# Eight convolution layers with attention over their history: the outer taps' products in three rounded passes, their weights streamed, and four history rows fewer

## The chip, the cores and the metric

The kernel runs on one core of a Trainium2 chip. The metric is the time of one execution on the device in microseconds, lower is better. The engines are called PE (TensorE), DVE (VectorE), ACT (ScalarE), POOL (GpSimd) and SP (SyncE, which here only starts transfers) in the profile.

## The reference

An input of 32 images, 128 channels, 28 x 28, goes through 8 layers. Cut to what matters:

```python
for idx in range(8):
    x = relu(conv3x3(x, conv_w[idx]) + conv_b[idx])       # 128 -> 128 channels, 'SAME'
    nh, nc = dsu(x.mean((-2, -1)), ht, ct)                # a small gated cell
    if idx != 0:
        k = k * dsu(k, nh[0], nc[0])                      # state of image 0 drives all images
        v = v * dsu(v.mean((-2, -1)), nh[0], nc[0])[..., None, None]
    q = x.mean((-2, -1))
    w = softmax(q . k / sqrt(128))                        # over the earlier layers
    x = x + sum_t w[t] * v[t];  k, v = append(q), append(x)
```

All values are float32. The output is x after the last layer. Image 0 leads: its hidden state scales keys and values of every image in every layer, so no other image can go through a layer much before image 0.

## The kernel before

**The task.** One task is one layer of one image. A 3 x 3 convolution with columns split in even and odd ones is written as four products, each of three matmuls (one for each row of taps) over 392 or 378 columns: two "middle" products of the sums and differences of even and odd columns (`mid_terms`), and two "end" products (`end_terms`) for the outer taps. The sum of the middle products is collected in one PSUM bank; the seed on DVE (L931) writes `first_product` minus that sum in the second bank of the pair, and the end products are added to the two banks. Then comes relu over both, on ACT.

**Split operands.** Operands are float32 or float32r, a rounded type of the same size that takes less time in a matmul. The middle products are made of three passes over rounded operands: rounded weight by rounded term, remainder of the weight by rounded term, rounded weight by remainder of the term (`w_hi`, `w_lo`, `mid_hi`, `mid_lo`). ACT rounds the terms (`round_middle`, L738), POOL subtracts to get the remainders (`rest`, L1123, two halves of 392). The end products are single passes in plain float32; their weights (`end_weight`, 384 KB for a layer) are streamed from DRAM for each task into a ring of `W_RING` = 3 tiles.

**The slots.** `plan()` gives each task a slot number. The tasks of one image stand at least 5 slots apart (6 for image 0, `LEAD_GAP`), in between run other images. A task can only be placed when a row of the history `hist_all` is free for its output; there are `HIST` = 33 rows, of which `SCRATCH_ROWS` = 7 are used as working space for the weights until slot 24 (`SCRATCH_FREE`). Where no task can be placed the slot stays empty. Every engine runs `step(slot)` for all slots, in an order written out by hand, and waits on semaphores.

**Who does what in a slot**, for the task `cur` of the slot, `prev` of the slot before, `near` of the one after, `coming` of the one after that, `behind` of two slots before, `behind3` of three:

- PE: scores of `behind`; first middle product of `cur` (`begin`, waits for the rounded middle terms and their first remainder); joint cell matmuls in every fourth slot; even and odd end product of `prev` (`even_end` waits for the seed; `odd_end` signals `conv_done`); second middle product of `cur` (`middle_sum`, waits for ACT's copy of the first one, and signals `sum_done`).
- DVE: the seed of `prev` (waits for `sum_done`); the rest of the attention sum of `behind3`, in place in its history row (L998, all operands in SBUF); maximum of the scores of `behind`; `form_end(near)` (L958); softmax factors of `behind`; the first `head` steps of its attention sum, which go from and mostly to the PSUM banks (L998 too); `form_middle(coming)` (L951, L952).
- ACT: exponentials of `behind`; `copy_first(cur)` (L803); tanh of the joint cells; `round_middle(near)`; relu of `prev` (L835) and its query; `form_edges(near)` (L823); in the slot ahead of a joint update the copies for it.
- POOL: the cells of image 0 and of the joint updates (one joint update serves the tasks of four slots); then the two remainders of `near`'s middle terms, which wait until DVE has the factors of `behind` (semaphore `link`), so that they lie beside its steps in the banks.
- SP: loads of x, stores, and `stream` of the end weights.

While the first slots run, the weights of the later layers are prepared, three rounds to a layer, one for each row of taps: PE transposes, ACT gathers in `staged`, DVE combines, ACT rounds (`round_weights`), DVE subtracts (`rest_weights`), and SP stores `staged` in DRAM as `end_weights`.

## Time and profile before

| | us |
|---|---|
| median of 3 runs | 2188.42 (2184.02 to 2188.48) |
| profiled execution | 2185.77 |
| its span, first to last instruction | 2183.9 |
| PE busy | 2039.6 (93%) |
| DVE busy | 1743.6 (80%) |
| ACT busy | 946.4 (43%) |
| POOL busy | 721.1 (33%) |

The chain that ended last is followed back from the last instruction to what released it: 83% of it lies on PE, 9% on DVE. TensorE's clock is granted by the chip; the mean over the run was 0.973 of the full 2.4 GHz, and in the page's 40 equal slices it is below nine tenths only in the sixth and seventh (273 to 382 us), where slots are empty and PE waits, and in the last.

### The profile page before, as it was taken

To read this page: it belongs to the slowest core of one execution; us is meant where nothing else is said; L and a number is where in the kernel's file an instruction comes from. 1 tells how busy PE (TensorE), PEld (TensorE's weight loads), DVE (VectorE), ACT (ScalarE), POOL (GpSimd) and SP (SyncE) were. 2 spreads that over 40 slices of the span, in tenths; PEclk is the share of its full clock that TensorE was granted. 3 is DMA by queue.
4 is the path that set the end of the run, shared out by engine and by line. 5 is a ranking of instruction groups with operands and counts; after the bars stand their busy time and mean duration, and the time that the engine had idled before them with its cause. 6 is when DMAs were issued, how large, how long until landed. Compare 5 with 4: busy or idle time off the path is not lost.

```text
span 2183.9 us, 30626 instructions
## 1 busy us (share of the span) xinstructions
PE 2039.6 (93%) x9179; PEld 1545.5 (71%) x9179; DVE 1743.6 (80%) x3131; ACT 946.4 (43%) x2987; POOL 721.1 (33%) x1298
## 2 busy tenths in 40 slices
PE   8999947899999999999999999999999999999985
PEld 7777735667777777777777777777777777777754
DVE  5667635989877888889888888888888887788998
ACT  4554412334434444444444444444444444444332
POOL 2333312233333333333333333333333333333331
PEclk9999967999999999999999999999999999999998
DMA  5331101112212212222211221222112221111110
GB/s 170 89 93 59 37 22 37 44 52 66 64 61 66 66 52 66 66 66 66 66 58 56 69 61 64 66 66 66 59 59 66 66 73 59 51 59 52 51 51 37
DMA packets 49556, 136.33 MB, mean 62 GB/s; under 512 B 6314, under 2 KB 6388, under 8 KB 49396
## 3 DMA queue, kind: packets, MB, share of 16 engines
q1 hardware_dynamic: 49396, 134.38, 19.7%
q8 instruction: 78, 1.28, 0.2%
q14 instruction: 82, 0.67, 0.1%
HBM read 118.37 MB, written 15.99 MB: 62 GB/s over the span
## 4 chain that ended last, share of the span: by engine, by line
PE 83%; DVE 9%; issue 3%; POOL 2%; ACT 2%; DMA 0%; ACTq 0%; DVEq 0%; SPq 0%; POOLq 0%
PE banks L550 77%; DVE hist_all L998 5%; PE banks L596 3%; PE banks L651 2%; PE banks L639 1%; DVE banks L931 1%; DVE mid_terms L951 1%; DVE banks L998 1%; POOL mid_lo L1123 1%; PE banks L623 0%; DVE mid_terms L952 0%; ACT banks L835 0%; POOL state L1114 0%; POOL state L1116 0%; ACT first_product L803 0%
## 5 line engine op out<-in xcount | busy, mean ns | idle before, releaser
L550 PE MATMUL banks<-end_terms,end_weight 128*128 128x378 f32 (+1 forms) x3072 | 1043.0, 489 | 4.8 <-DVE banks L931 4.0
L1123 POOL TENSOR_TENSOR mid_lo<-mid_terms,mid_hi 128x392 fp32r<-128x392 f32 x512 | 541.7, 1079 | 951.2 <-ACT mid_hi L738 894.0
L550 PEld LDWEIGHTS banks<-end_terms,end_weight 128*128 128x128 f32 x3072 | 575.5, 191 | 352.2 <-issue 15.1
L550 PE MATMUL banks<-mid_hi,w_hi 128*128 128x378 f32 (+1 forms) x1536 | 617.9, 402 | 49.8 <-POOL mid_lo L1123 33.4
L550 PE MATMUL banks<-mid_lo,w_hi 128*128 128x378 f32 (+1 forms) x1536 | 525.5, 342 | 0.0
L550 PE MATMUL banks<-mid_hi,w_lo 128*128 128x378 f32 (+1 forms) x1536 | 524.7, 342 | 0.0
L931 DVE TENSOR_TENSOR banks<-first_product,banks 128x392 f32<-128x392 f32 x256 | 145.6, 569 | 304.4 <-PE banks L550 302.4
L998 DVE SCALAR_TENSOR_TENSOR hist_all<-hist_all,factors 128x784 f32<-128x784 f32 x351 | 379.3, 1081 | 7.2
L835 ACT ACTIVATE banks<-banks,conv_bias 128x784 f32<-128x784 f32 x217 | 192.5, 887 | 403.8 <-PE banks L550 403.8
L550 PEld LDWEIGHTS banks<-mid_hi,w_hi 128*128 128x128 f32 x1536 | 295.2, 192 | 90.7 <-issue 27.3
L998 DVE SCALAR_TENSOR_TENSOR banks<-hist_all,factors,banks 128x784 f32<-128x784 f32 x328 | 340.0, 1037 | 6.1
L550 PEld LDWEIGHTS banks<-mid_hi,w_lo 128*128 128x128 f32 x1536 | 295.5, 192 | 29.2
L550 PEld LDWEIGHTS banks<-mid_lo,w_hi 128*128 128x128 f32 x1536 | 294.8, 192 | 0.0
L808 ACT ACTIVATE weights<-banks,neg_max 128x5 f32<-128x5 f32 (+6 forms) x224 | 58.8, 263 | 447.1 <-DVE neg_max L973 447.1
L998 DVE SCALAR_TENSOR_TENSOR hist_all<-hist_all,factors,banks 128x784 f32<-128x784 f32 x217 | 223.6, 1030 | 6.6
L738 ACT ACTIVATE mid_hi<-mid_terms 128x784 fp32r<-128x784 f32 x256 | 218.2, 852 | 19.3 <-DVE mid_terms L952 16.0
L958 DVE TENSOR_TENSOR end_terms<-hist_all 128x728 f32<-128x728 f32 x224 | 204.8, 914 | 1.0 <-PE banks L550 1.0
L803 ACT ACTIVATE first_product<-banks 128x392 f32<-128x392 f32 x256 | 126.3, 493 | 169.6 <-PE banks L550 166.7
L951 DVE TENSOR_TENSOR mid_terms<-hist_all 128x392 f32<-128x392 f32 x224 | 161.8, 722 | 2.4 <-POOL mid_lo L1123 2.2
L952 DVE TENSOR_TENSOR mid_terms<-hist_all 128x392 f32<-128x392 f32 x224 | 154.2, 689 | 0.0
L596 PEld LDWEIGHTS banks<-state,query_wide 128*128 128x128 f32 x448 | 68.1, 189 | 110.5 <-issue 108.3
L1096 POOL TENSOR_TENSOR taken<-joint_gates 128x72 f32<-128x72 f32 (+17 forms) x63 | 21.2, 336 | 355.7 <-ACT joint_gates L791 355.7
(88 smaller groups left out, 1276.9 us busy)
## 6 DMA issues: line engine op xcount, KB each, us to landing
end_weight<-end_weights SPq DMA_DIRECT2D x256, 384.0 KB, 3.0
x_in<-in_x SPq DMA_DIRECT2D x32, 392.0 KB, 3.6
out<-hist_all SPq DMA_DIRECT2D x32, 392.0 KB, 4.0
hist_all<-in_L_conv_conv_w SPq DMA_DIRECT2D x8, 576.0 KB, 4.4
end_weights<-hist_all SPq DMA_DIRECT2D x8, 384.0 KB, 4.4
hist_all<-in_L_conv_ih_w SPq DMA_DIRECT2D x1, 48.0 KB
hist_all<-in_L_conv_hh_w SPq DMA_DIRECT2D x1, 48.0 KB
hist_all<-in_L_conv_conv_b SPq DMA_DIRECT2D x1, 4.0 KB
```

What stands on the lines that cost most here:

```text
L550: mm = nc.tensor.matmul(bank[:, o0 * HALF:o1 * HALF], w[:, 3 * (m % 2) + row, :], terms[:, m % 2, (o0 + row - 1) * HALF:(o1 + row - 1) * H ...
L596: nc.tensor.matmul(score_ps[:, 0:t.layer], query_wide[:, t.attending % 2, :], state[:, t.image, 0, 0:t.layer], start=True, stop=True).then ...
L738: nc.scalar.activation(mid_hi[t.n % 2][:, :, :], mid_terms[t.n % 2][:, :, :], ACT.Copy).then_inc(mid_rounded, 1)
L803: nc.scalar.activation(first_product[:, :], sum_bank(t), ACT.Copy, scale=2.0).then_inc(first_copied, 1)
L808: nc.scalar.activation(weights[:, b, 0:l], score_ps[:, 0:l], ACT.Exp, bias=neg_max[:, b, :], accum_out=weights[:, b, l:l + 1]).then_inc(ex ...
L835: nc.scalar.activation(dst, both_banks(t), ACT.Relu, bias=conv_bias[:, l:l + 1], accum_out=state[:, t.image, 0, l:l + 1]).then_inc(relu_do ...
L931: nc.vector.tensor_tensor(diff_bank(t), first_product[:, :], sum_bank(t), ALU.subtract).then_inc(seeded, 1)
L951: nc.vector.tensor_tensor(rows[:, 0], even, odd, ALU.add)
L952: nc.vector.tensor_tensor(rows[:, 1], odd, even, ALU.subtract).then_inc(mid_formed, 1)
L958: nc.vector.tensor_tensor(view(end_terms[t.n % DEPTH][:, :, :], 0, [[PLANE + 1, 2], [HALF, H], [1, HALF - 1]]), view(both, 1, [[PLANE - 1, ...
L998: ins = nc.vector.scalar_tensor_tensor(dst, planes(layer_of(t, u)), factors[:, b, u:u + 1], acc, ALU.mult, ALU.add)
L1123: nc.gpsimd.tensor_tensor(mid_lo[t.n % 2][:, m, :], mid_terms[t.n % 2][:, m, :], mid_hi[t.n % 2][:, m, :].bitcast(f32), ALU.subtract).then ...
```

## The change

The end products are split like the middle ones.

- Weights: `staged` gets, behind the six raw blocks, six rounded ones and six remainders (`round_weights` and `rest_weights` have one more instruction each). SP stores these twelve blocks (768 KB for a layer) once the remainders are ready, and streams them for each task into a ring of 2 tiles in place of 3, one slot later than before. The scratch grows to 11 rows.
- Terms: ACT rounds the end terms in one instruction of 784 (`round_end`), behind `form_edges` at the end of its slot. POOL subtracts, in two halves of 392 (`rest_of_end`), at the start of the slot of the task itself, once `sum_done` of the task before has come; that is also what the seed waits for.
- PE: `even_end` waits for the new signals and each end product is nine matmuls over float32r operands in place of three over float32.
- Space: `HIST` falls from 33 to 29 rows, `end_terms` from 3 to 2 tiles, `end_hi` and `end_lo` have 2 each.

```diff
-HIST = 33
-SCRATCH_ROWS = 7
+HIST = 29
+SCRATCH_ROWS = 11
-W_RING = 3
+W_RING = 2
...
             def store_weights(l):
-                sp.wait_ge(w_gathered, 3 * (l + 1))
-                sp.dma_start(end_weights[l], staged[:, l % 2].rearrange("p k o -> p (k o)")).then_inc(
+                sp.wait_ge(w_ready, 3 * (l + 1))
+                sp.dma_start(end_weights[l], staged[:, l % 2, 6:18].rearrange("p k o -> p (k o)")).then_inc(
                     w_stored[l % 2], 16)
...
-                if n is not None and n % 3 == 2:
-                    store_weights(n // 3)
-                if AT.get(slot + 2):
-                    stream(AT[slot + 2])
+                m = round_in(slot - 2)
+                if m is not None and m % 3 == 2:
+                    store_weights(m // 3)
+                if AT.get(slot + 1):
+                    stream(AT[slot + 1])
...
-                    pairs = ((end_weight[t.n % W_RING], end_terms[t.n % DEPTH]),)
+                    w, hi, lo = end_weight[t.n % W_RING][:, :, :].bitcast(f32r), end_hi[t.n % 2], end_lo[t.n % 2]
+                    pairs = ((w[:, 0:6], hi), (w[:, 6:12], hi), (w[:, 0:6], lo))
...
             def even_end(t):
-                pe.wait_ge(end_formed, t.number + 1)
-                pe.wait_ge(edges_formed, t.number + 1)
+                pe.wait_ge(end_rounded, t.number + 1)
+                pe.wait_ge(end_rest, t.number + 1)
...
+                nc.scalar.activation(staged[:, l % 2, 6 + r:12:3].bitcast(f32r), staged[:, l % 2, r:6:3], ACT.Copy)
...
+            def round_end(t):
+                some(act, conv_done, done_by(t.n - 2))
+                act.wait_ge(edges_formed, t.number + 1)
+                act.wait_ge(end_formed, t.number + 1)
+                nc.scalar.activation(end_hi[t.n % 2][:, :, :], end_terms[t.n % 2][:, :, :], ACT.Copy).then_inc(
+                    end_rounded, 1)
...
                     form_edges(near)
+                    round_end(near)
...
+                nc.vector.tensor_tensor(staged[:, l % 2, 12 + r:18:3].bitcast(f32r), staged[:, l % 2, r:6:3],
+                                        staged[:, l % 2, 6 + r:12:3], ALU.subtract)
...
+            def rest_of_end(t):
+
+                if AT.get(t.n - 1):
+                    pool.wait_ge(sum_done, AT[t.n - 1].number + 1)
+                some(pool, conv_done, done_by(t.n - 2))
+                pool.wait_ge(end_rounded, t.number + 1)
+                for m in (1, 0):
+                    ins = nc.gpsimd.tensor_tensor(end_lo[t.n % 2][:, m, :], end_terms[t.n % 2][:, m, :],
+                                                  end_hi[t.n % 2][:, m, :].bitcast(f32), ALU.subtract)
...
             def step(slot):
                 quad, lead, lead3 = QUADS.get(slot), leader(slot, 2), leader(slot, 3)
-                near = AT.get(slot + 1)
+                cur, near = AT.get(slot), AT.get(slot + 1)
+                if cur is not None:
+                    rest_of_end(cur)
```

**On PE**, at the end products of layer 6 of image 12, in the middle of the run. Before:

```order
2835 L550 MATMUL banks<-end_terms,end_weight 128x392 [waits seeded,w_streamed2,edges_formed,end_formed]
2836 L550 MATMUL banks<-end_terms,end_weight 128x378 x2
2837 L550 MATMUL banks<-end_terms,end_weight 128x392
2838 L550 MATMUL banks<-end_terms,end_weight 128x378 x2
2839 L550 MATMUL banks<-mid_hi,w_hi 128x392 [waits second_rest,first_copied]
```

Now:

```order
3847 L555 MATMUL banks<-end_hi,end_weight 128x392 [waits seeded,w_streamed0,end_rest,end_rounded]
3848 L555 MATMUL banks<-end_hi,end_weight 128x392
3849 L555 MATMUL banks<-end_lo,end_weight 128x392
3850 L555 MATMUL banks<-end_hi,end_weight 128x378 x2
3851 L555 MATMUL banks<-end_lo,end_weight 128x378
3852 L555 MATMUL banks<-end_hi,end_weight 128x378 x2
3853 L555 MATMUL banks<-end_lo,end_weight 128x378
3854 L555 MATMUL banks<-end_hi,end_weight 128x392 x2
```

Six matmuls in float32 (each leaves two records in a trace) have become eighteen in float32r, and the first of them waits for POOL's remainders.

**On POOL**, in the slots around the same task. Before:

```order
560 L1123 TENSOR_TENSOR mid_lo<-mid_terms,mid_hi 128x392 [waits mid_rounded,link]
561 L1123 TENSOR_TENSOR mid_lo<-mid_terms,mid_hi 128x392 [waits mid_rounded]
562 L1123 TENSOR_TENSOR mid_lo<-mid_terms,mid_hi 128x392 [waits mid_rounded,link]
563 L1123 TENSOR_TENSOR mid_lo<-mid_terms,mid_hi 128x392 [waits mid_rounded]
564 L1123 TENSOR_TENSOR mid_lo<-mid_terms,mid_hi 128x392 [waits mid_rounded,link]
565 L1123 TENSOR_TENSOR mid_lo<-mid_terms,mid_hi 128x392 [waits mid_rounded]
566 L1096 TENSOR_TENSOR taken<-joint_gates 128x2x20 [waits joint_tanh_done,joint_copied]
```

Now:

```order
807 L1140 TENSOR_TENSOR mid_lo<-mid_terms,mid_hi 128x392 [waits mid_rounded,link]
808 L1140 TENSOR_TENSOR mid_lo<-mid_terms,mid_hi 128x392 [waits mid_rounded]
809 L1150 TENSOR_TENSOR end_lo<-end_terms,end_hi 128x392 [waits end_rounded,conv_done,sum_done]
810 L1150 TENSOR_TENSOR end_lo<-end_terms,end_hi 128x392
811 L1140 TENSOR_TENSOR mid_lo<-mid_terms,mid_hi 128x392 [waits mid_rounded,link]
812 L1140 TENSOR_TENSOR mid_lo<-mid_terms,mid_hi 128x392 [waits mid_rounded]
813 L1150 TENSOR_TENSOR end_lo<-end_terms,end_hi 128x392 [waits end_rounded,conv_done,sum_done]
814 L1150 TENSOR_TENSOR end_lo<-end_terms,end_hi 128x392
815 L1113 TENSOR_TENSOR taken<-joint_gates 128x2x28 [waits joint_tanh_done,joint_copied]
```

A slot begins with the pair for `end_lo`; the joint cell and the pair for `mid_lo` come behind it.

**On ACT**, in the slot in which the end terms of that task are made. Before:

```order
1155 L835 ACTIVATE banks,state<-banks,conv_bias 128x2x392 [waits conv_done]
1156 L845 ACTIVATE query_wide<-state 128x128 [waits scores_ready,relu_done]
1157 L847 ACTIVATE state<-state 128x1
1158 L823 ACTIVATE end_terms<-hist_all 128x2x28 [waits attended,conv_done]
1159 L773 ACTIVATE joint_hidden<-hidden 32x2 [waits hh_relu,seq_done,joint_done,joint_gates_mm]
```

Now:

```order
1300 L848 ACTIVATE banks,state<-banks,conv_bias 128x2x392 [waits conv_done]
1301 L858 ACTIVATE query_wide<-state 128x128 [waits scores_ready,relu_done]
1302 L860 ACTIVATE state<-state 128x1
1303 L829 ACTIVATE end_terms<-hist_all 128x2x28 [waits attended,end_rest]
1304 L835 ACTIVATE end_hi<-end_terms 128x784 [waits end_formed,edges_formed,conv_done]
1305 L814 ACTIVATE weights<-banks,neg_max 128x4 [waits max_ready]
1306 L809 ACTIVATE first_product<-banks 128x392 [waits first_done,seeded]
```

The rounding of the end terms stands ahead of the next slot's exponentials and of the copy of the first product.

## Rows read from the trace of the kernel before

**Rows 1.** The page: engines, busy us (share of the span) xinstructions.
```profile
PE 2039.6 (93%) x9179; PEld 1545.5 (71%) x9179; DVE 1743.6 (80%) x3131; ACT 946.4 (43%) x2987; POOL 721.1 (33%) x1298
```

**Rows 2.** The page's costliest groups: count | busy us, mean ns | idle before.
```profile
L1123 POOL TENSOR_TENSOR mid_lo<-mid_terms,mid_hi 128x392 fp32r<-128x392 f32 x512 | 541.7, 1079 | 951.2 <-ACT mid_hi L738 894.0
L738 ACT ACTIVATE mid_hi<-mid_terms 128x784 fp32r<-128x784 f32 x256 | 218.2, 852 | 19.3 <-DVE mid_terms L952 16.0
```

**Rows 3.** Chain that ended last, in order of time: start us, us, what.
```profile
1012.51 7.24 PE banks L550 x30
...
1020.25 7.12 PE banks L550 x30
```

**Rows 4.** Timeline of PE in the same slot: start us, us, instruction.
```profile
1021.77 4.02 PE L550 MATMUL banks<-end_terms,end_weight 128*128 128x392 f32 x12
```

**Rows 5.** Busy us by stretch: length, PE, PEld, DVE, ACT, POOL, clock, DMA.
```profile
442.00:2184.00 1742.00, 1668.49 (x7513) 1256.19 (x7512) 1464.37 (x2562) 768.61 (x2398) 584.56 (x1020) 0.99 0.20 61
1003.43:1066.34 62.91, 61.88 (x280) 46.66 (x280) 53.15 (x94) 28.76 (x89) 21.78 (x38) 1.00 0.20 64
1035.10:1043.48 8.38, 8.27 (x44) 6.16 (x41) 3.29 (x6) 5.00 (x18) 4.46 (x14) 1.00 0.15 42
1019.86:1027.48 7.62, 7.48 (x32) 5.61 (x32) 6.91 (x13) 3.20 (x9) 1.99 (x2) 1.00 0.34 104
```

**Rows 6.** Timeline of DVE and POOL at two places where they overlap.
```profile
404.14 3.25 DVE L998 SCALAR_TENSOR_TENSOR hist_all<-hist_all,factors 128x784 f32<-128x784 f32 x2
403.83 2.73 POOL L1123 TENSOR_TENSOR mid_lo<-mid_terms,mid_hi 128x392 fp32r<-128x392 f32 x2
...
501.73 1.51 DVE L998 SCALAR_TENSOR_TENSOR hist_all<-hist_all,factors 128x784 f32<-128x784 f32 x1
503.24 1.67 DVE L958 TENSOR_TENSOR end_terms<-hist_all 128x728 f32<-128x728 f32 x1
```

**Rows 7.** DVE with a PSUM operand: the seed (min/median/max ns), attention in banks.
```profile
L931 DVE TENSOR_TENSOR banks<-first_product,banks x256: 555/571/572, 21.2 to 2159.5; 128x392 f32<-128x392 f32 x128
...
L998 DVE SCALAR_TENSOR_TENSOR banks<-hist_all,factors,banks 128x784 f32<-128x784 f32 x328 | 340.0, 1037 | 6.1
```

**Rows 8.** DVE with all tensors in SBUF: groups; L952's min/median/max ns.
```profile
L998 DVE SCALAR_TENSOR_TENSOR hist_all<-hist_all,factors 128x784 f32<-128x784 f32 x351 | 379.3, 1081 | 7.2
L951 DVE TENSOR_TENSOR mid_terms<-hist_all 128x392 f32<-128x392 f32 x224 | 161.8, 722 | 2.4 <-POOL mid_lo L1123 2.2
L952 DVE TENSOR_TENSOR mid_terms<-hist_all 128x392 f32<-128x392 f32 x224 | 154.2, 689 | 0.0
L958 DVE TENSOR_TENSOR end_terms<-hist_all 128x728 f32<-128x728 f32 x224 | 204.8, 914 | 1.0 <-PE banks L550 1.0
...
L952 DVE TENSOR_TENSOR mid_terms<-hist_all x224: 552/559/1400, 46.5 to 2143.8; 128x392 f32<-128x392 f32 x112
```

**Rows 9.** Timeline of ACT and POOL around the joint-update slot from 1003.43 on.
```profile
1001.78 0.89 ACT L835 ACTIVATE banks<-banks,conv_bias 128x784 f32<-128x784 f32 x1 [2.56 <-PE banks L550]
1003.12 0.29 ACT L823 ACTIVATE end_terms<-hist_all 128x56 f32<-128x56 f32 x1
1007.82 0.22 ACT L791 ACTIVATE joint_gates<-banks 128x60 f32<-128x60 f32 x1
...
1011.02 2.32 POOL L1123 TENSOR_TENSOR mid_lo<-mid_terms,mid_hi 128x392 fp32r<-128x392 f32 x2
```

**Rows 10.** Timeline of DVE: seeds of 0.5, 0.6, 0.7 and 1.7 (image.layer).
```profile
272.23 0.57 DVE L931 TENSOR_TENSOR banks<-first_product,banks 128x392 f32<-128x392 f32 x1 [1.85 <-PE banks L550]
304.47 0.57 DVE L931 TENSOR_TENSOR banks<-first_product,banks 128x392 f32<-128x392 f32 x1 [8.56 <-PE banks L550]
340.13 0.57 DVE L931 TENSOR_TENSOR banks<-first_product,banks 128x392 f32<-128x392 f32 x1 [5.30 <-PE banks L550]
441.94 0.56 DVE L931 TENSOR_TENSOR banks<-first_product,banks 128x392 f32<-128x392 f32 x1
```

**Rows 11.** Transfers by line: count, KB each, median us from issue to landing.
```profile
end_weight<-end_weights SPq DMA_DIRECT2D x256, 384.0 KB, 3.0
```

31 lines of the change are left out of this document (19 added, 12 removed).

## The prediction

> **What bounds the kernel now.** I read the busy shares first, then the costliest groups, then two views of one stretch in the middle of the run: the chain that ended last, and the busy time per slot. TensorE is busy 2039.6 of 2183.9 us, VectorE 1743.6 [rows 1]. In the middle the chain is almost only TensorE: a slot without a joint update is 7.62 us long [rows 5], 30 records of the convolution in 7.12 us [rows 3] and 0.5 us for the scores and what lies around them; the 12 records of the end products take 4.02 us of it [rows 4]. TensorE is the bound there. But VectorE is close behind: over eight slots (62.91 us) TensorE is busy 61.88 and VectorE 53.15, and of VectorE's 9.8 idle us some 5.1 lie in the one slot in which it has little to do (busy 3.29 of 8.38) [rows 5]. So a gain on TensorE of more than about 0.7 us a slot (7.62 less the 6.91 of a typical slot [rows 5]) needs a VectorE that is not slowed.
>
> The profiled execution took 2185.8 us, 1.9 more than its span; the median of the runs is 2188.4. My sum is made against 2185.8.
>
> **The gain on TensorE.** The 18 records of the middle products take 7.12 - 4.02 = 3.10 us, 0.172 each. An end product in plain float32 leaves two records of 0.335 us for each matmul, 0.67 us; three passes over rounded operands are 3 x 0.172 = 0.52. For a task, 4.02 us become 18 x 0.172 = 3.10: 0.92 us less, 256 times 236 us. TensorE's busy time would be 2040 - 236 = 1804 us. If nothing else moved, this alone would give about 1950 us.
>
> **ScalarE** gets one more 784-wide rounding a task, like `mid_hi`'s, 852 ns each [rows 2]: 218 us on top of an engine that is free over half of the time. It is in the way at one place. Its tail in a slot begins when `conv_done` comes (relu at 1001.78) and ended with the edges at 1003.12 + 0.29 = 1003.41 [rows 9], 1.6 us; `round_end` makes that 2.5 us. The middle product behind `conv_done` takes 1.55 us, so the rounded end terms are there about 1.0 us after `sum_done`, and only then can GpSimd begin with their remainders.
>
> **GpSimd** gets two subtractions of 1.08 us [rows 2] for each task, 553 us on 721 [rows 1, 2]. It has room. What they cost, they cost VectorE.
>
> **What the remainders cost VectorE, the term that decides.** Where a VectorE step has all its tensor operands in SBUF and GpSimd is subtracting, both take longer, in turn. The two attention steps behind the seed at 403.66 took 3.25 us together beside a GpSimd pair that took 2.73 in place of 1.99 [rows 5, 6]; without it they take 2 x 1.04 [rows 7], so 1.15 us was lost. At 501.73 one such step took 1.51 and the end terms' subtraction behind it 1.67, against 1.04 and 0.91: 1.24 lost. The 392-wide subtraction has a median of 559 ns and a maximum of 1400 [rows 8], 0.84 us for a full block. Steps with a PSUM operand don't feel it: all 256 seeds lie between 555 and 572 ns, whatever GpSimd did, and the 328 attention steps within the banks have a mean of 1037 [rows 7]. The old remainders of the middle terms wait for the factors and so run beside such steps. Their loss can be read from the means: (722 - 559) x 224 + (689 - 559) x 224 + (1081 - 1035) x 351 = 82 us [rows 8], 0.16 us for one of the 512 subtractions.
>
> The new pair is queued at the head of GpSimd's slot to run beside the seed. The seed needs no shared operand path but lasts only 0.57 us, the pair lasts 2.0 us and starts some 1 us late by the ScalarE tail above. Behind the seed come the rest of the attention (all SBUF), then the end terms' subtraction (all SBUF). So the place is that of the rows at 403 and 501. I call c the loss of VectorE in a slot. Its lower bound is today's rate, 2 x 0.16 = 0.32. Its upper bound is two full blocks, 2 x 0.84 = 1.68. I take 1.0, the middle of 0.76 (a slot in which only the end terms' subtraction is hit) and 1.24; the rows at this very place are nearest to it.
>
> A rule of the Trainium skill speaks against the change here: the page SBUF — State Buffer, section "Who interferes with whom", says that a VectorE instruction with two SBUF inputs contends with a GpSimd instruction that reads SBUF, and that the one that comes second waits out the whole of the other. By this rule to the letter the step at 404.14 would have begun only when GpSimd's first subtraction (403.83 and 1.0) was over and taken 1.7 us, the one behind it 2.0, 3.7 together; the trace agrees on who blocks whom, but has 3.25. What it would give is rival (4).
>
> **History rows and the front of the run.** The planner, worked through with the new constants, gives 293 slots in place of 275, 32 of them empty in place of 14. The tasks of image 0 stand in slots 0, 6, 12, 24, 30, 36, 42, 48 in place of 0, 6, ... 42. Before, 42 tasks had been seeded by 441.94 us, the last of them layer 7 of image 1 [rows 10]; now that task is in slot 65 and has 37 others ahead of it. By parts: the first 17 slots gain 17 x 0.92 = 16 us and lose some 4, since the first end weights are stored only when their remainders are ready and are twice as many; the six empty slots 18 to 23 cost some 25 us to the next seed (they are full of weight rounds); up to layer 4 of image 0 (slot 30) I come to 224 us. Then three chain-bound layers of image 0 in place of two: 31, 32 and 35.5, from the 32.2 and 35.7 between the seeds at 272.23, 304.47 and 340.13 [rows 10]; then 15 for the two slots to the next seed, 45 for five slots, and 28 and 24 for two follower chains with empty slots. Sum 435 us, with four tasks fewer done than at 442.
>
> **The sum.** Behind that point VectorE is the bound. It was busy 1464.4 us from 442 us on [rows 5]; four more tasks at 1743.6/256 = 6.8 add 27; the new losses are 218 c. Its idle time there was 277.6 us of 1742 [rows 5], nearly all for TensorE. I leave 70: some 2 us for each eight slots, in the slot with little VectorE work, and some at the end. So span = 435 + 1491 + 70 + 218 c = 1996 + 218 c; with c = 1.0 2214, and 2216 with the 1.9 around the span. The limits of c give 2068 and 2364. The change breaks even at c = 0.86. What is late next in a typical slot is the seed, and behind it the even end product, which waits for it.
>
> The rest is hidden. A slot's weights are 768 KB in place of 384; 384 KB land in 3.0 us [rows 11], so 768 in 6.0 at most if the queue is free. They are asked for at `conv_done` in the slot ahead of the task's own, and used in the slot behind it: 1.6 us, a slot of 7 and 2 us, some 10 us later. If the queue were 4 us late, each microsecond more would stand on TensorE's path 256 times. The extra weight subtractions are 24 x 0.4 = 10 us on VectorE in the front (256 columns, where 392 take 0.56 [rows 8]), counted in the 435.
>
> **Rivals.** (1) The losses stay near today's rate, c = 0.32 to 0.6, because VectorE lags so far that the pair falls beside attention steps in the banks. For it: all but 351 of the 28 x 32 = 896 attention steps are such steps [rows 8]. Against it: the pair starts where the order puts SBUF-only steps. It gives 2070 to 2130, 2100. (2) A series over the engines, the slow one: in a joint-update slot ScalarE copies the first product only behind the exponentials, which wait for VectorE's maximum behind the slowed attention; its tanh follows (at 1007.82, 4.4 us behind the seed, now), then GpSimd's chain, then the remainders at 1011.02 that the next task's first product waits for [rows 9]. That product starts at 1012.51 now [rows 3], with no time to spare. With 1.15 us of losses ahead of the maximum and 0.9 on ScalarE it slides past the time that VectorE needs: 1.5 us in each of some 56 such slots is 84 us, 2300. It decides once these remainders end more than about 9 us behind the seed. (3) The end products don't take 0.172 us (the streamed weights are seen through another type): at 0.34 TensorE would need 540 us more; or the weights land late. Both end above 2300. (4) VectorE's steps wait out every subtraction in full: 0.7 and 1.0 us in place of the 1.15 together in the row, so c = 1.45 and 2314. Against it stands that row.
> This last is what the page's rule would give.
>
> **Chances.** The forecast case 0.52, its own range 2150 to 2275, since c and the front are each uncertain by some 40 us; rival (1) 0.28; rival (2) 0.15; rivals (3) and (4) 0.02 and 0.03. Range 2085 to 2300: it takes in most of rival (1) and the middle of rival (2). Less than 0.2% can't be told from no change here. Of the forecast case 0.11 lie on the fast side and 0.05 within 0.2%, so faster is 0.28 + 0.11 = 0.39, same 0.05, slower 0.56.
>
> **What the new profile would show.** The gain: 18 end records in about 3.1 us where TensorE is at full clock, TensorE busy near 1800. The losses: means of the SBUF-only steps well above 1081, 722 and 914, the seeds still at 570, VectorE busy near 2000, and idle under 100 us behind the front where it is 278 now. The front: layer 7 of image 1 seeded at 435. I would be wrong if the attention steps behind the seed stay near 1.1 us (then rival 1), or if first products wait for `mid_lo` in the joint slots (rival 2).

## The result, and the profile after

The changed kernel takes 2342.0 us (median of 4 runs, 2331.1 to 2346.3) against 2186.7 for the kernel before (4 runs): ratio 1.070, 95% interval 1.066 to 1.074, so 7% slower. The forecast was 2216 with a range up to 2300. The profiled execution took 2343.7, its span is 2341.9. Times here and below are of fast executions; one execution of the kernel with the rows alone took 4205.1 us, in another state of the chip, and stands in no median below.

The page of the kernel after, busy us by engine (as rows 1):

```profile
PE 1960.6 (84%) x10727; PEld 1826.9 (78%) x10727; DVE 2038.1 (87%) x3155; ACT 1163.2 (50%) x3273; POOL 1431.6 (61%) x1818
```

TensorE fell by 79 us in place of 236, VectorE rose by 294 and is now the busiest engine. The costliest groups of the kernel after (columns as in rows 2; L555 are the products, L1150 the new pair, L1140 the old one, L835 the new rounding, L948 the seed):

```profile
L1150 POOL TENSOR_TENSOR end_lo<-end_terms,end_hi 128x392 fp32r<-128x392 f32 x512 | 675.3, 1339 | 299.8 <-ACT end_hi L835 289.0
L1140 POOL TENSOR_TENSOR mid_lo<-mid_terms,mid_hi 128x392 fp32r<-128x392 f32 x512 | 575.9, 1146 | 369.4 <-ACT mid_hi L744 297.9
L555 PE MATMUL banks<-mid_hi,w_hi 128*128 128x378 f32 (+1 forms) x1536 | 568.1, 370 | 167.0 <-POOL mid_lo L1140 82.5
L948 DVE TENSOR_TENSOR banks<-first_product,banks 128x392 f32<-128x392 f32 x256 | 144.2, 563 | 110.0 <-PE banks L555 109.4
L835 ACT ACTIVATE end_hi<-end_terms 128x784 fp32r<-128x784 f32 x256 | 220.2, 860 | 30.7 <-DVE end_terms L975 7.9
...
end_weight<-end_weights SPq DMA_DIRECT2D x256, 768.0 KB, 4.2
```

The new pair's steps take 1.34 us each (the old ones took 1.08 [rows 2]), so GpSimd too is held up. The weights land in 4.2 us, and the waits of this profile name no engine that waits for them. VectorE's groups with all tensors in SBUF, after, to be read beside rows 8, and its steps within the banks, beside rows 7:

```profile
L1015 DVE SCALAR_TENSOR_TENSOR hist_all<-hist_all,factors 128x784 f32<-128x784 f32 x320 | 423.6, 1324 | 6.4
L1015 DVE SCALAR_TENSOR_TENSOR banks<-hist_all,factors,banks 128x784 f32<-128x784 f32 x359 | 372.3, 1037 | 7.2
L975 DVE TENSOR_TENSOR end_terms<-hist_all 128x728 f32<-128x728 f32 x224 | 263.1, 1175 | 0.0
...
L969 DVE TENSOR_TENSOR mid_terms<-hist_all 128x392 f32<-128x392 f32 x224 | 202.1, 902 | 0.0
L968 DVE TENSOR_TENSOR mid_terms<-hist_all 128x392 f32<-128x392 f32 x224 | 179.3, 801 | 7.3 <-POOL mid_lo L1140 6.9
...
L1002 DVE SCALAR_TENSOR_TENSOR pooled_terms<-weights,inv_sum,state 128x7 f32<-128x7 f32 x32 | 22.5, 704 | 0.0
```

1081 became 1324 ns, 914 became 1175, 722 and 689 became 801 and 902; the steps within the banks stay at 1037 and the seeds at 563. The timeline of VectorE and GpSimd in one slot of the kernel after shows how:

```profile
1156.72 2.76 POOL L1150 TENSOR_TENSOR end_lo<-end_terms,end_hi 128x392 fp32r<-128x392 f32 x2 [0.33 <-ACT end_hi L835]
1156.73 0.56 DVE L948 TENSOR_TENSOR banks<-first_product,banks 128x392 f32<-128x392 f32 x1
1157.20 1.38 DVE L1015 SCALAR_TENSOR_TENSOR hist_all<-hist_all,factors 128x784 f32<-128x784 f32 x1
1158.50 0.15 DVE L990 TENSOR_REDUCE neg_max<-banks 128x1 f32<-128x2 f32 x1
1158.57 1.68 DVE L975 TENSOR_TENSOR end_terms<-hist_all 128x728 f32<-128x728 f32 x1
```

The seed passes untouched. The attention step behind it loses 0.3 us and the end terms' subtraction 0.8, 1.1 together, as in rows 6. Where the time is, by stretches of the kernel after, split at the seed of image 1 layer 7 (start:end, length, then busy us of PE, PEld, DVE, ACT, POOL, then the granted clock):

```profile
0.00:477.97 477.97, 348.62 (x1757) 327.28 (x1757) 297.47 (x542) 204.62 (x613) 218.94 (x342) 0.79 0.28 98
478.00:2341.90 1863.90, 1611.96 (x8970) 1499.60 (x8970) 1740.57 (x2614) 958.61 (x2660) 1212.64 (x1477) 0.97 0.31 104
```

My sum had 435 + 1709 (VectorE's busy time behind it, c = 1) + 70 (its idle time) = 2214. The rows give 478 + 1741 + 123 = 2342. So the front is 43 us longer than in the sum, VectorE's busy time 32 and its idle time 53; these make up the 128 between the sum and the span.

### The profile page after: what moved, and what is told of

Read it like the earlier page. It is cut to its first block and busy times, and to the rows that moved or that the text cites. A ratio compares the mean times of both kernels' runs of the same rounds, so it can differ in the third digit from the quotient of the medians.

```text
span 2341.9 us, 35081 instructions
## 1 busy us (share of the span) xinstructions
PE 1960.6 (84%) x10727; PEld 1826.9 (78%) x10727; DVE 2038.1 (87%) x3155; ACT 1163.2 (50%) x3273; POOL 1431.6 (61%) x1818
## 5 line engine op out<-in xcount | busy, mean ns | idle before, releaser
L555 PE MATMUL banks<-end_hi,end_weight 128*128 128x378 f32 (+1 forms) x3072 | 821.3, 349 | 59.0 <-DVE banks L948 58.0
L1150 POOL TENSOR_TENSOR end_lo<-end_terms,end_hi 128x392 fp32r<-128x392 f32 x512 | 675.3, 1339 | 299.8 <-ACT end_hi L835 289.0
L1140 POOL TENSOR_TENSOR mid_lo<-mid_terms,mid_hi 128x392 fp32r<-128x392 f32 x512 | 575.9, 1146 | 369.4 <-ACT mid_hi L744 297.9
L555 PE MATMUL banks<-mid_hi,w_hi 128*128 128x378 f32 (+1 forms) x1536 | 568.1, 370 | 167.0 <-POOL mid_lo L1140 82.5
L555 PEld LDWEIGHTS banks<-end_hi,end_weight 128*128 128x128 f32 x3072 | 569.4, 195 | 79.2 <-issue 74.5
L555 PE MATMUL banks<-mid_lo,w_hi 128*128 128x378 f32 (+1 forms) x1536 | 537.9, 350 | 0.0
L555 PE MATMUL banks<-mid_hi,w_lo 128*128 128x378 f32 (+1 forms) x1536 | 536.4, 349 | 0.0
L555 PE MATMUL banks<-end_lo,end_weight 128*128 128x378 f32 (+1 forms) x1536 | 529.5, 345 | 0.0
L555 PEld LDWEIGHTS banks<-mid_hi,w_hi 128*128 128x128 f32 x1536 | 303.2, 197 | 196.3 <-issue 79.0
L1015 DVE SCALAR_TENSOR_TENSOR hist_all<-hist_all,factors 128x784 f32<-128x784 f32 x320 | 423.6, 1324 | 6.4
L1015 DVE SCALAR_TENSOR_TENSOR banks<-hist_all,factors,banks 128x784 f32<-128x784 f32 x359 | 372.3, 1037 | 7.2
L555 PEld LDWEIGHTS banks<-mid_hi,w_lo 128*128 128x128 f32 x1536 | 304.7, 198 | 0.0
L555 PEld LDWEIGHTS banks<-mid_lo,w_hi 128*128 128x128 f32 x1536 | 304.2, 198 | 0.0
L555 PEld LDWEIGHTS banks<-end_lo,end_weight 128*128 128x128 f32 x1536 | 298.6, 194 | 0.0
L814 ACT ACTIVATE weights<-banks,neg_max 128x3 f32<-128x3 f32 (+6 forms) x224 | 58.2, 260 | 473.0 <-DVE neg_max L990 471.9
L975 DVE TENSOR_TENSOR end_terms<-hist_all 128x728 f32<-128x728 f32 x224 | 263.1, 1175 | 0.0
L948 DVE TENSOR_TENSOR banks<-first_product,banks 128x392 f32<-128x392 f32 x256 | 144.2, 563 | 110.0 <-PE banks L555 109.4
L835 ACT ACTIVATE end_hi<-end_terms 128x784 fp32r<-128x784 f32 x256 | 220.2, 860 | 30.7 <-DVE end_terms L975 7.9
```

The costliest lines, as they stand in the source:

```text
L555: mm = nc.tensor.matmul(bank[:, o0 * HALF:o1 * HALF], w[:, 3 * (m % 2) + row, :], terms[:, m % 2, (o0 + row - 1) * HALF:(o1 + row - 1) * H ...
L814: nc.scalar.activation(weights[:, b, 0:l], score_ps[:, 0:l], ACT.Exp, bias=neg_max[:, b, :], accum_out=weights[:, b, l:l + 1]).then_inc(ex ...
L835: nc.scalar.activation(end_hi[t.n % 2][:, :, :], end_terms[t.n % 2][:, :, :], ACT.Copy).then_inc(end_rounded, 1)
L948: nc.vector.tensor_tensor(diff_bank(t), first_product[:, :], sum_bank(t), ALU.subtract).then_inc(seeded, 1)
L975: nc.vector.tensor_tensor(view(end_terms[t.n % 2][:, :, :], 0, [[PLANE + 1, 2], [HALF, H], [1, HALF - 1]]), view(both, 1, [[PLANE - 1, 2], ...
L1015: ins = nc.vector.scalar_tensor_tensor(dst, planes(layer_of(t, u)), factors[:, b, u:u + 1], acc, ALU.mult, ALU.add)
```

## The experiments

Three theories stood at the start. **A**: VectorE and GpSimd collide at operands in SBUF, as forecast. **B**: the plan with 29 rows costs the time. **C**: the rounding and the pair, at the heads of ScalarE's and GpSimd's queues, hold up the update chains behind them. The times are medians; each run had the kernel before beside it on its chip (2183 to 2188 us).

**The pair cut away.** GpSimd's two subtractions are cut to 4 columns into a small tile, `end_lo` stays zero: the product of the end terms' remainders is left out.

```diff
-ins = nc.gpsimd.tensor_tensor(end_lo[t.n % 2][:, m, :], end_terms[t.n % 2][:, m, :],
-                              end_hi[t.n % 2][:, m, :].bitcast(f32), ALU.subtract)
+ins = nc.gpsimd.tensor_tensor(tiny[:, t.n % 2, m, 0:4], end_terms[t.n % 2][:, m, 0:4],
+                              end_terms[t.n % 2][:, m, 4:8], ALU.subtract)
```

> The changed kernel, but GpSimd's two subtractions for the end terms' remainders are cut from 392 columns to 4 (the remainders stay zero, the products and all waits are kept, so the output lacks their part). Theory A (the pair and VectorE's SBUF-only steps get in each other's way): VectorE's busy time falls from 2038 by about 256 x 1.1 = 280 us to 1760, and the time by 200 to 300 us to 2040 to 2140. Theory B (the time was lost by the empty slots of the plan with 29 rows): the time stays above 2280. Theory C (ScalarE's rounding at the head of its queue holds up the chains): a small fall, above 2250.

Measured: 2152.3 us, ratio 0.985 (0.984 to 0.987), 12 us above the range of A and far below those of B and C. The pair costs 190 us. VectorE is busy 1773.7 us, 264 less, 1.03 us for each task. The small steps that are left in the pair's place take 392 ns each on GpSimd. The same groups in this kernel, for comparison with those of after:

```profile
L1017 DVE SCALAR_TENSOR_TENSOR hist_all<-hist_all,factors 128x784 f32<-128x784 f32 x320 | 340.4, 1064 | 6.4
...
L977 DVE TENSOR_TENSOR end_terms<-hist_all 128x728 f32<-128x728 f32 x224 | 214.1, 956 | 0.0
L971 DVE TENSOR_TENSOR mid_terms<-hist_all 128x392 f32<-128x392 f32 x224 | 166.7, 744 | 0.0
L970 DVE TENSOR_TENSOR mid_terms<-hist_all 128x392 f32<-128x392 f32 x224 | 156.4, 698 | 9.4 <-POOL mid_lo L1144 9.0
...
L1004 DVE SCALAR_TENSOR_TENSOR pooled_terms<-weights,inv_sum,state 128x7 f32<-128x7 f32 x32 | 7.4, 232 | 0.0
```

These four large groups make up 83 + 49 + 35 + 23 = 190 of the 264 us. Another 60 lie in the small steps that make the softmax factors and the pooled terms (the last row: 232 to 704 ns), and 14 in the steps of layer 0. Only the first two groups, 132 us or 0.52 us a task, are steps that the prediction counted. The stretch behind the front is:

```profile
459.43:2152.00 1692.57, 1563.53 (x8970) 1477.72 (x8970) 1516.97 (x2614) 958.45 (x2663) 782.79 (x1483) 0.99 0.35 114
```

VectorE is idle there for 176 us, TensorE for 129.

**Rows alone.** The kernel before with two constants changed, measured twice.

```diff
-HIST = 33
-SCRATCH_ROWS = 7
+HIST = 29
+SCRATCH_ROWS = 11
```

> The kernel before with nothing but HIST = 29 and SCRATCH_ROWS = 11, so the plan of the changed kernel with the old products. Theory B: this alone costs 80 us or more, 2270 or above. Theory A: 20 to 50 us (four tasks fewer done when layer 7 of image 1 is seeded, 4 x 8 = 32 us, and a little for the three new gaps at the end), 2205 to 2240.

> The kernel before with 29 history rows and 11 scratch rows and nothing else, once more for its profile (its time was 2240 us, 57 above before). Theory B: the front shows it, image 1 layer 7 seeded some 20 to 35 us later than 441.9, and the rest is in the slots that stay without a task later (287 numbered slots against 270); PE and VectorE busy times as in the kernel before within 15 us.

Measured: 2239.4 us, ratio 1.026 (1.024 to 1.028), and 2239.4 again. The plan costs 57 us: less than the 80 that B asked for, and a little more than the 20 to 50 that A left for it. 17 of it have come by image 1 layer 7, which is seeded at 459.1 in place of 441.9, less than the 20 to 35 expected.

**Pair and rounding cut away.** ScalarE rounds only 4 columns of the end terms as well and `end_hi` stays zero: both end products are left out, while all their matmuls run.

```diff
-nc.scalar.activation(end_hi[t.n % 2][:, :, :], end_terms[t.n % 2][:, :, :], ACT.Copy)
+nc.scalar.activation(tiny_hi[:, t.n % 2, :, 0:4], end_terms[t.n % 2][:, :, 0:4], ACT.Copy)
```

> As the one with the small pair, and ScalarE's rounding of the end terms is cut to 4 columns too (both operands of the end products stay zero). What is left of the change is TensorE's gain, the weights and the plan. Theory A: within 30 us of the small pair alone. Theory C: 60 us or more below it. The prediction's own sum with c = 0 would give 2000.

Measured: 2128.7 us, ratio 0.975 (0.974 to 0.977). Now the change is laid out in steps: before 2183, rows +57, products on TensorE -111, rounding +24, pair +190. The step of -111 holds besides the products all else that differs between the two kernels: the weights' extra work and streaming, the smaller rings, and the small steps that are left of rounding and pair. The products were to bring 236. In this kernel's PE timeline 18 end records run from 1018.53 to 1021.67, where the next product starts, 3.14 us; the forecast was 3.10:

```profile
1018.53 0.52 PE L557 MATMUL banks<-end_hi,end_weight 128*128 128x392 f32 x2
...
1021.50 0.33 PE L557 MATMUL banks<-end_lo,end_weight 128*128 128x378 f32 x1
1021.67 0.34 PE L557 MATMUL banks<-mid_hi,w_hi 128*128 128x392 f32 x1
```

But over 140 tasks in the middle the products occupy TensorE for 6.56 us a task against 7.25 with the rows alone, 0.69 less, not 0.92. Most of the difference is in what the old products took. In the slot of rows 4, the next lines of the timeline of the kernel before are:

```profile
1025.33 0.63 PE L550 MATMUL banks<-mid_hi,w_hi 128*128 128x392 f32 x1
1025.81 0.34 PE L550 MATMUL banks<-mid_hi,w_lo 128*128 128x392 f32 x1
```

The twelve end records start at 1021.77 and the next product at 1025.33, 3.56 us later; the 4.02 us of rows 4 run on beside it. That product needs 0.48 us until the next one starts, where 0.17 is usual, so the float32 products and the change back from them cost 3.56 + 0.31 = 3.87 us. Against 3.14 that is 0.73 us a task at full clock.

**Pair late.** The pair moves from the head of GpSimd's queue behind the joint chain, between the halves of the next task's middle remainder, and no longer waits for `sum_done` of the task before.

```diff
                 rest(t, 0, first_rest)
+                if AT.get(t.n - 1):
+                    rest_of_end(AT[t.n - 1])
                 rest(t, 1, second_rest)
...
-                if cur is not None:
-                    rest_of_end(cur)
```

> The changed kernel in full, with GpSimd's pair for the end terms moved from the head of its slot into the middle terms' pair, behind the wait for the factors, where VectorE's next steps work in the banks. Theory A: fewer of VectorE's steps are hit; its busy time falls from 2038 to 1850 to 1950 and the time to 2200 to 2290. If only the head of the queue matters (theory C) the time falls too, but VectorE's busy time stays near 2038.

Measured: 2323.5 us, ratio 1.065 (1.063 to 1.067), 19 less. All of that is in the front (seed of 1.7 at 455.7, not 478.0); behind it the span is 1864.9 us against 1863.9. A had forecast 2200 to 2290 and VectorE busy 1850 to 1950; it is busy 1990.4, 48 less than after. The stretch behind the front, and VectorE's longest wait for GpSimd in the whole run (us in total, times, longest), are:

```profile
455.69:2320.60 1864.91, 1620.26 (x8970) 1496.61 (x8970) 1694.13 (x2614) 957.49 (x2663) 1136.59 (x1485) 0.97 0.31 104
...
DVE end_terms L975 <- POOL end_lo L1148: 53.4, 30, 3.9
```

Behind the front VectorE works 46 us less than in the kernel after, and none of it arrives: it is idle 171 us in place of 123. The wait of 53 us is new: the step that forms the end terms waits 30 times for the late pair, which still reads the tile that this step is to write. C holds in the front alone. In the kernel after, the timelines of ACT, POOL and PE show a place in it:

```profile
82.92 0.86 ACT L835 ACTIVATE end_hi<-end_terms 128x784 fp32r<-128x784 f32 x1
...
83.95 2.44 POOL L1150 TENSOR_TENSOR end_lo<-end_terms,end_hi 128x392 fp32r<-128x392 f32 x2 [1.13 <-ACT end_hi L835]
...
86.17 0.41 PE L644 MATMUL banks<-state,w 128*32 128x2 f32 x8 [2.46 <-ACT gates L763]
86.34 0.53 POOL L1081 TENSOR_TENSOR own_taken<-gates 128x4 f32<-128x4 f32 x1
```

The tanh that TensorE waits 2.46 us for (it ends at 86.12) is queued behind the rounding and the joint copies. The cell update of image 0 (L1081) needs that tanh too and starts when the pair ends, about 0.2 us later: at this place the rounding holds the chain up more than the pair.

**Pair and rounding late.** In addition `round_end(cur)` stands behind `round_middle(near)`.

```diff
                     form_edges(near)
-                    round_end(near)
...
                     round_middle(near)
+                if cur is not None:
+                    round_end(cur)
```

> The changed kernel with both extra steps moved off the heads of their queues: GpSimd's pair behind the link of the joint chain, between the two halves of the next task's middle remainder (as in the run with the pair late, 2323.5 us), and now ScalarE's rounding of the end terms behind the rounding of the next task's middle terms. Theory C (the rounding at the head of ScalarE's queue holds up the tanh and the copies of the update chain, in the front above all): 2300 us or less, with seeds of the front earlier by 10 us or more at 1.7. Theory A (the loss is the operands that VectorE and GpSimd fetch at the same time, whose number is unchanged) : 2315 to 2330, the same as with the pair late. Against both: the remainder of the end terms now comes later than PE wants it, 2340 or more.

Measured: 2318.8 us, ratio 1.061 (1.059 to 1.063), another 5 us less, inside the range of A; C asked for 20 or more. The front got 11 us longer and the rest 14 shorter. C is no main cause.

**Half a pair.** Of the two subtractions the first is whole, the second cut to 4 columns, its half of `end_lo` left at zero.

```diff
+o, i = (end_lo[t.n % 2], end_hi[t.n % 2][:, m, :].bitcast(f32)) if m else (tiny, end_terms[t.n % 2][:, m, 4:8])
-ins = nc.gpsimd.tensor_tensor(end_lo[t.n % 2][:, m, :], end_terms[t.n % 2][:, m, :],
-                              end_hi[t.n % 2][:, m, :].bitcast(f32), ALU.subtract)
+ins = nc.gpsimd.tensor_tensor(o[:, m, :] if m else o[:, t.n % 2, m, 0:4],
+                              end_terms[t.n % 2][:, m, :] if m else end_terms[t.n % 2][:, m, 0:4],
+                              i, ALU.subtract)
```

> The changed kernel with one of GpSimd's two subtractions of the pair whole and the other cut to four columns (the remainder of that half is left at zero, so a small part of the end product is missing). Both whole cost 190 us (2342 against 2152). If each subtraction takes its own share of VectorE's time (theory A, priced per subtraction): 2235 to 2260, VectorE busy near 1906, halfway between 1774 and 2038. If it is the place of the pair in GpSimd's queue rather than its length that costs: 2300 or more. If it only costs once VectorE has passed PE: below 2220.

Measured: 2249.9 us, ratio 1.030 (1.028 to 1.032), VectorE busy 1912.8 us, both as A forecast. The first subtraction costs 98 us and the second 92: the price goes by the subtraction.

**The pair in the old kernel.** Kernel before, 29 rows, and a pair of subtractions of the same size at the head of each slot, into spare tiles that nothing reads.

```diff
+pool.wait_ge(edges_formed, t.number + 1)
+pool.wait_ge(end_formed, t.number + 1)
+for m in (1, 0):
+    nc.gpsimd.tensor_tensor(spare_lo[t.n % 2][:, m, :], end_terms[t.n % DEPTH][:, m, :],
+                            end_terms[t.n % DEPTH][:, 1 - m, :], ALU.subtract)
```

> The kernel before with 29 rows (2240 us) and with a pair of subtractions of the same size at the head of each of GpSimd's slots, into two spare tiles that nothing reads; PE's work is as before. This prices the pair where PE sets the pace. Theory A: VectorE loses as many microseconds as in the changed kernel, 256 x 1.0 to 1.1 us, busy from about 1744 to some 2010 to 2040, and since PE's 7.7 us a slot are about level with VectorE's 6.5 + 1.1 = 7.6, the time rises by far less: 2270 to 2340. If the pair costs its 190 us wherever it stands: 2420 to 2440. If the loss of VectorE in the changed kernel comes from something else of it: VectorE stays under 1850 and the time at 2240 to 2260.

Measured: 2358.2 us, ratio 1.079 (1.078 to 1.081); VectorE is busy 2034.1 us, 284 more than the 1750.0 of the rows alone, 1.11 a task. The time rose by 119 us, more than the 30 to 100 I expected. VectorE loses as much in a kernel in which TensorE set the pace, and even there it costs.

**Two passes.** The pass over `end_lo` is left out, with tiles and pair; the product lacks the end terms' remainders. First with 29 rows, then with 32 in the room that became free (the joint cell's tanh shares a tile).

```diff
-pairs = ((w[:, 0:6], hi), (w[:, 6:12], hi), (w[:, 0:6], lo))
+pairs = ((w[:, 0:6], hi), (w[:, 6:12], hi))
```

> The end product in two passes, rounded terms by rounded weights and by the weights' remainders; the pass of the terms' remainders is left out, with its two tiles and GpSimd's pair, so a small part of the product is missing; 29 rows. Against the run with the pair cut to four columns (2152 us, PE busy 1905, VectorE 1774) PE has 6 records fewer in each of 256 tasks, 1536 records by about 0.17 us = 261 us less. If slots there are set in turn by PE and by VectorE (the reading of the uneven slots, 5.95 to 9.2 us): most PE-limited slots fall to VectorE's 6.8 to 8.2 us, 2152 goes to 2040 to 2100. If the chains through the queues of ScalarE and GpSimd set the slot: 2130 to 2152, nearly nothing.

> The same two passes with 32 history rows in place of 29 (the room of the two remainder tiles; the joint cell's tanh shares a tile to make it fit). Theory B (the plan with 29 rows costs some 57 us whatever the products are; it has 287 numbered slots against 270): 50 to 60 us below the two-pass run with 29 rows. If empty slots are hidden once VectorE sets the pace: under 20 us below it. The ratio to the kernel before should then be 0.91 to 0.94.

Measured: 2075.8 us, ratio 0.950 (0.949 to 0.952), and 2052.3, ratio 0.938 (0.936 to 0.941). Against the pair cut away TensorE is busy 216 us less (1905 to 1689) and 76 arrive, 30 in the front and 49 behind it in the profiles. Three rows more bring 24 us, not 50 to 60. The second is the fastest kernel here; it computes less than the kernels before and after.

**Two passes, pair kept.** The same line changed in the changed kernel, nothing else; GpSimd makes remainders that nobody reads.

> The changed kernel whole, pair included, but PE leaves out the pass that reads the remainders of the end terms (6 records in each of 256 tasks, some 261 us of PE): a small part of the product is missing. Without the pair the same cut gave 76 us (2152 to 2076). If VectorE sets the pace of the changed kernel in nearly all slots: 2300 to 2335. If the slots are still shared between PE and VectorE: 2260 to 2290.

Measured: 2290.7 us, ratio 1.049 (1.047 to 1.051), between the two ranges. TensorE is busy 223 us less and 51 arrive, 16 in the front and 35 behind it: VectorE leads, but in some slots TensorE still counts.

**One remainder tile, 31 rows.** All products whole, the pair late, `end_lo` one tile, so `conv_done` of the task before is waited for; the joint cell's tanh shares a tile here too.

```diff
-HIST = 29
+HIST = 31
-end_lo = [sb(f"end_lo{b}", [128, 2, PLANE], f32r) for b in range(2)]
+end_lo = [sb("end_lo0", [128, 2, PLANE], f32r)] * 2
```

> All products exact as in the changed kernel, the pair late as in the run with 2323.5 us, but the end terms' remainders in one tile in place of two, and the two rows of room given to the history: 31 rows (271 numbered slots in place of 287). Theory B (rows cost 57 us): 2265 to 2285. The single tile makes GpSimd wait until PE has finished the task before; if that wait comes to weigh, the pair ends later than PE wants it and the time stays at 2310 or more.

Measured: 2305.1 us, ratio 1.055 (1.054 to 1.057), 18 below the pair late and between the two ranges. The front takes 448.1 in place of 455.7, and 10 more come behind it. Either the rows are worth less here than with the old products, or the wait for the single tile takes some of their gain back; the two were not separated.

**Less work for VectorE.** In the kernel with the pair cut away, VectorE forms the end terms of 2 image rows of 28; the rest keeps old values.

```diff
-view(end_terms[t.n % 2][:, :, :], 0, [[PLANE + 1, 2], [HALF, H], [1, HALF - 1]])
+view(end_terms[t.n % 2][:, :, :], 0, [[PLANE + 1, 2], [HALF, 2], [1, HALF - 1]])
```

> The run with the pair cut to four columns (2152 us), and in it VectorE's subtraction that forms the end terms (224 of 956 ns, 214 us) cut from 28 rows of the image to 2, so that it reads and writes old values for the rest and the output is not the reference's. VectorE loses about 170 to 180 us of busy time. If TensorE and VectorE are level there and take turns in limiting slots: 50 to 100 us of it arrive, 2050 to 2100, as 76 us of TensorE's 216 did. If VectorE is the bound of that kernel, as my sum had it: 150 us or more, 2000 or less. If the chains through the queues of ScalarE and GpSimd are: under 30 us, 2120 or more.

Measured: 2143.5 us, ratio 0.981 (0.978 to 0.983). VectorE is busy 142 us less and only 9 arrive, inside the range that stood for the chains. But TensorE hardly waits for chains in the middle: it is busy 56.45 of 59.01 us over eight slots (windows of this kernel, columns as above).

```profile
990.52:1049.53 59.01, 56.45 (x330) 53.63 (x329) 49.43 (x96) 35.13 (x98) 25.50 (x54) 1.00 0.37 121
448.23:2138.20 1689.97, 1568.48 (x8970) 1483.23 (x8970) 1397.12 (x2614) 959.96 (x2660) 720.41 (x1477) 0.98 0.35 115
```

Behind the front VectorE works 120 us less than with the pair cut away and the span is 3 us shorter. So without the pair VectorE is not the bound there. TensorE is the nearer to it, but not alone, since a third of what TensorE was relieved of arrived. It shows slot by slot. The pair cut away, eight slots from seed to seed (length, PE, PEld, DVE, ...):

```profile
1002.08:1008.05 5.97, 5.86 (x34) 5.54 (x32) 4.12 (x7) 3.23 (x8) 4.30 (x4) 1.00 0.33 116
1008.05:1017.92 9.87, 9.16 (x59) 8.58 (x60) 8.02 (x13) 6.97 (x22) 5.24 (x16) 1.00 0.34 119
1017.92:1024.00 6.08, 5.91 (x35) 5.52 (x33) 6.01 (x14) 3.22 (x10) 2.37 (x4) 1.00 0.29 78
1024.00:1030.94 6.94, 6.79 (x40) 6.50 (x40) 6.76 (x13) 4.01 (x11) 2.79 (x4) 1.00 0.33 116
1030.94:1039.15 8.21, 7.95 (x51) 7.63 (x51) 8.07 (x16) 5.00 (x14) 3.20 (x5) 1.00 0.44 117
1039.15:1046.07 6.92, 6.66 (x39) 6.06 (x38) 5.82 (x14) 4.42 (x16) 2.66 (x12) 1.00 0.40 143
1046.07:1054.07 8.00, 6.93 (x39) 6.61 (x39) 7.74 (x14) 4.04 (x11) 5.12 (x7) 1.00 0.48 149
1054.07:1061.23 7.16, 7.16 (x42) 7.16 (x43) 7.05 (x15) 4.19 (x10) 2.74 (x4) 1.00 0.36 120
```

Each slot lasts as long as the larger of PE's and DVE's time, and up to 0.7 us more. The sums are 59.15 us for the slots and 57.45 for the larger ones, but 56.42 and 53.59 for PE and DVE alone. The kernel after, the same eight places:

```profile
1074.93:1080.94 6.01, 5.15 (x29) 4.78 (x28) 6.01 (x6) 2.87 (x8) 5.67 (x4) 1.00 0.21 60
1080.94:1090.76 9.82, 9.13 (x59) 8.51 (x60) 8.04 (x14) 6.97 (x22) 7.01 (x17) 1.00 0.31 114
1090.76:1097.64 6.88, 6.72 (x39) 6.30 (x38) 6.81 (x14) 3.95 (x10) 4.77 (x4) 1.00 0.32 103
1097.64:1107.34 9.70, 8.02 (x45) 7.33 (x43) 9.52 (x12) 4.06 (x10) 7.06 (x6) 1.00 0.32 120
1107.34:1115.55 8.21, 6.61 (x39) 6.00 (x40) 8.07 (x16) 4.29 (x13) 2.35 (x3) 1.00 0.28 87
...
1122.48:1132.63 10.15, 8.41 (x38) 8.07 (x38) 8.64 (x13) 4.61 (x13) 7.49 (x12) 0.83 0.39 118
1132.63:1140.89 8.26, 8.19 (x47) 8.05 (x47) 8.15 (x13) 4.63 (x10) 5.46 (x5) 1.00 0.45 149
```

Here DVE is the larger in six of eight, yet the slot of 9.82 us is still PE's. In the slot of 10.15 us the granted clock was 0.83, so TensorE spent part of it at the lower level (1.2 GHz). The same over 136 slots in the middle of each kernel, from the 73rd seed on (mean us a slot):

| kernel | slot | PE | DVE | larger of the two |
|---|---|---|---|---|
| rows alone | 7.84 | 7.68 | 6.61 | 7.70 |
| less VectorE work | 7.39 | 7.06 | 6.17 | 7.08 |
| pair cut away | 7.41 | 7.06 | 6.73 | 7.19 |
| half a pair | 7.85 | 7.17 | 7.29 | 7.51 |
| after | 8.24 | 7.29 | 7.74 | 7.90 |
| two passes, pair kept | 8.12 | 6.38 | 7.75 | 7.82 |
| two passes, 29 rows | 7.25 | 6.28 | 6.83 | 6.95 |
| pair late | 8.25 | 7.34 | 7.52 | 7.75 |
| pair and rounding late | 8.19 | 7.33 | 7.56 | 7.76 |
| one remainder tile, 31 rows | 8.29 | 7.31 | 7.55 | 7.80 |

In the first seven kernels the slot is the last column and 0.14 to 0.34 us more. With the pair moved it is 0.43 to 0.50 us more, the wait for the late pair among it. So the last column tells which cut brings more, and not how much: less work for VectorE lowers it by 0.11 and the slot by 0.02, less work for TensorE by 0.24 and the slot by 0.16. TensorE's own column moves as well. With the same products it is busy 0.23 us a slot more in the kernel after than with the pair cut away, and two things differ there: it pauses 1.9 times a slot in place of 1.3, and the last matmul ahead of a pause shows its full length (0.33 us) where others show 0.17 until the next one starts; and the granted clock over these slots was 0.99 in place of 1.00.

**Two passes, rounding late.** The version with 32 rows, and in it the move of `round_end` from above.

> The two-pass version with 32 rows (2052 us), with ScalarE's rounding of the end terms moved behind the rounding of the next task's middle terms. Behind the front the same move gave 13 us beside the late pair (1865 to 1851) and lost 11 in the front (456 to 467). Theory C at work here too: 2035 to 2050, a few us below. If the end product now waits for the rounding: 2060 or more.

Measured: 2059.7 us, ratio 0.943 (0.940 to 0.946) beside 0.938 (0.936 to 0.941): no gain, where C had forecast a few us.

## Why the prediction was wrong

The direction was right; the size was not, by 126 us on the medians, and the time lies above the range. The steps:

- **The gain on TensorE** (236 us) was sized too high. The new end records take what I said (3.14 us for 3.10). The old ones did not: I took the 4.02 us of rows 4 as theirs, but the last 0.46 of it lie beside the next product, and with the change back they cost 3.87. So 0.69 to 0.73 us a task was there to gain in place of 0.92, and 111 us arrived in the kernel's time. I had let TensorE fall to 1804; without rounding and pair it stood at 1889.5.
- **The loss c** held in its number: 1.0 forecast, 1.03 by the pair cut away, 1.11 in the old kernel, and about 1.02 behind the front (VectorE busy 1740.6 against 1517.0 there, 224 us where the sum had 218). Its working did not hold, and the number was luck in part. I counted the attention step and the end terms' subtraction only; these lose 0.52 us a task. The other half sits in steps that I left out: the subtractions for the middle terms (58 us), the small steps (60) and layer 0 (14).
- **"Behind that point VectorE is the bound"**, with 70 us of idle time whatever c is, is the step that failed most. With c = 0 the sum gave 1996; the kernel with the pair cut away takes 2152. Of these 156 us 24 are in the front, 26 in VectorE's busy time, and 106 in its idle time: 176 us where I left 70. The two engines stood nearly level (7.06 and 6.73), and slots are unequal, so that now one and now the other has more to do. With c = 1 VectorE leads by 0.45 us and its idle time falls to 123, still 53 more than I left, so the pair costs 190 us where the formula had 218. The break-even, c = 0.86 by my sum, is near 0.17 by an estimate from the runs: the pair cut away is 30 us below before, and the first subtraction costs 98 for 0.54 of c.
- **The front** failed by 43 us (478 for 435). Rows alone 459.1, products -10.7, rounding +11.1, pair +18.5. I gave the first 17 slots 12 us net for the products; the seed of 2.2 came 2.9 us earlier (159.5 to 156.6), and in the kernel after, with rounding and pair, at 170.9. Layer 4 of image 0, forecast at 224, was seeded at 246.0, half of the 43 us. I gave rounding and pair nothing in the front, though they stand ahead of the chains that set it. Beside this the granted clock of TensorE, 0.90 over the front before, was 0.85 with the rows alone, 0.83 with the products, 0.79 after: more of the time at the lower level (1.2 GHz) and less at full speed (2.4 GHz), while TensorE was busy for a smaller share of the front (371 of 442 us before, 349 of 478 after). How much of the 43 us is the clock's was not separated.
- **Hidden costs**: the weights (4.2 us, nobody waits) and ScalarE's room held. ScalarE's rounding was not free: 24 us.

The rivals: (1), a low c, was refuted. (2), the series in the joint slots, did not come as told: TensorE's wait for the middle remainders is 82.5 us in the kernel after and 82.2 with the pair cut away. Only 26.5 of the 82.5 lie behind the front, where this rival had 84, and moving the pair behind that chain changed nothing there. (3) is refuted by the 3.14 us and by the weights' 4.2. (4), every subtraction waited out in full, c = 1.45, is above what was measured. That (2) and (4) name times nearer to 2342 (2300 and 2314) than the forecast does says nothing for them, since (4) shares the sum's front and idle time, and the wait that (2) rests on stayed small.

The Trainium skill, page SBUF — State Buffer, section "Who interferes with whom", holds that the second of the two is fully blocked. The trace agrees at single places (in the front two 392-column steps beside the middle remainders took 1.39 us each, 0.83 over their 0.56); in the slot shown above only 0.3 and 0.8 us were lost. Steps with a bank operand are spared in the trace (563 and 1037 ns). The two steps in the front, from the timeline of VectorE after:

```profile
64.39 1.39 DVE L968 TENSOR_TENSOR mid_terms<-hist_all 128x392 f32<-128x392 f32 x1
65.70 1.39 DVE L969 TENSOR_TENSOR mid_terms<-hist_all 128x392 f32<-128x392 f32 x1
```

What stays open: what the 0.14 to 0.50 us above the larger engine consist of was not tried apart. Neither was the plan's cost in a kernel with three passes and 33 rows, for which there is no room, nor the clock's share in the front and in TensorE's busy time.

## What to carry to other kernels

Before work is taken off the bound, write down both engines' busy time slot by slot and sum the larger of the two: where they come within a few per cent of each other, as here, that sum is a better guide than either engine's total, and waits of some tenths of a us a slot still come on top. Read what a group of pipelined matmuls takes from its first start to the start of what follows, not from the length of its merged row: here that was 3.56 us (3.87 with the change back) for a row of 4.02. In this kernel GpSimd's pair was paid by VectorE at about half its length (1.0 us for 2.0 us of subtraction), as it lay beside steps that work from SBUF alone. A cheaper product that needs a new remainder of its operands should be counted with the time and the room that the remainder takes; here leaving that pass out, and with it the remainder's share of the result, gave 0.938 where the whole gave 1.070.

## What the runs showed of the hardware

The collisions reach steps that hardly have work: a 7-column step of VectorE took 704 ns on average in the kernel after and 232 with the pair cut away, the largest rise; most of the others of this kind rose by 50 to 135 ns. GpSimd pays as well: 1339 ns for a subtraction of the new pair, where the old one's took 1079 in the kernel before. And the loss of VectorE a task is nearly the same (1.03 and 1.11 us) in two kernels whose slots differ in order and in length; it goes with the number of subtractions (139 us of VectorE's time for the first, 125 for the second).
